# Three joints between the stages of a fused attention and feed-forward kernel, rearranged

## What was changed

There are changes at each of the three joints.

Ahead of gate: TensorE transposes the normalised first batch into four PSUM banks in step 72 of the attention, before the scale is known. The global maximum is taken by a TensorE transpose, a VectorE reduction of one row and a broadcasting matmul instead of by GpSimd. VectorE then rounds the turned batch from PSUM in four parts, ScalarE makes the high halves and VectorE the low ones directly in `XB[0]`, and the first product waits part by part. Banks are numbered from 4 on (`(k + 4) % 8`).

```diff
+                if s == 72:
+
+                    e.wait_ge(s_qn, 4)
+                    e.wait_ge(s_p, NU)
+                    for j in range(4):
+                        for k in range(4):
+                            t = e.transpose(PB[:, j, k * 128:(k + 1) * 128], XA[0][:, j, k * 128:(k + 1) * 128], id32[:])
+                    t.then_inc(s_tx, 1)
...
+            e.wait_ge(s_a, NU)
+            e.wait_ge(s_g, 1)
+            e.transpose(PB[0:1, 6, 0:128], gm[:, 14:15], id32[:]).then_inc(s_gt, 1)
+            e.wait_ge(s_gx, 1)
+            e.matmul(PB[:, 6, 128:129], ones[:], amr[0:1, 9:10], start=True, stop=True).then_inc(s_gb, 1)
...
-            e.wait_ge(s_ga, 1)
-            e.tensor_scalar(gm[:, 0:1], gm[:, 15:16], 1.0 / QMAX, 1e-12, ALU.mult, ALU.max).then_inc(s_g, 1)
+            e.wait_ge(s_gt, 1)
+            e.tensor_reduce(amr[0:1, 9:10], PB[0:1, 6, 0:128], AX.X, ALU.max).then_inc(s_gx, 1)
+            e.wait_ge(s_gb, 1)
+            e.tensor_scalar(gm[:, 0:1], PB[:, 6, 128:129], 1.0 / QMAX, 1e-12, ALU.mult, ALU.max).then_inc(s_g, 1)
...
-            e.wait_ge(s_g, 1)
-            e.partition_all_reduce(gm[:, 15:16], gm[:, 14:15], 128, bass.bass_isa.ReduceOp.max).then_inc(s_ga, 1)
...
+        def dve_first_levels(e):
+
+            def low(kk):
+                e.wait_ge(s_qh0, kk + 1)
+                e.tensor_tensor(XB[0][:, 1, :, kk, :], XI[:, :, kk * 128:(kk + 1) * 128], XB[0][:, 0, :, kk, :],
+                                ALU.subtract).then_inc(s_ql0, 1)
+
+            e.wait_ge(s_tx, 1)
+            for kk in range(4):
+                e.tensor_scalar(XI[:, :, kk * 128:(kk + 1) * 128], PB[:, 0:4, kk * 128:(kk + 1) * 128], gm[:, 1:2], None,
+                                ALU.mult).then_inc(s_qi0, 1)
+                if kk:
+                    low(kk - 1)
+            low(3)
...
         def act_gate(e):
             e.wait_ge(s_g, 4)
+            for kk in range(4):
+                e.wait_ge(s_qi0, kk + 1)
+                e.activation(XB[0][:, 0, :, kk, :], XI[:, :, kk * 128:(kk + 1) * 128], ACT.Copy).then_inc(s_qh0, 1)
```

```diff
                     e.wait_ge(s_ev, 4 * m + 4)
                     e.dma_start(chunk(g_d, m), flat(OB[m % 3][:])).then_inc(s_ob[m % 3], 16)
+                    if m == NC - 3:
+
+                        sp_load_levels(e, 0)
+                        sp_load_gate(e, 0)
+                        sp_load_gate(e, 1)
...
         def sp_up(e):
-            sp_load_levels(e, 0)
-            sp_load_gate(e, 0)
-            sp_load_gate(e, 1)
```

```diff
-                        e.wait_ge(s_gs, NC)
-                        e.wait_ge(s_prm, m)
-                        e.tensor_tensor(PR[:, r, :], GS[m % 2][:, r * 512:(r + 1) * 512], ob[:, r, :], ALU.mult).then_inc(s_prd, 1)
-                        e.wait_ge(s_prd, r + 1)
-                        e.tensor_reduce(amf[:, 4 * m + r:4 * m + r + 1], PR[:, r, :], AX.X, ALU.max, apply_absolute_value=True).then_inc(s_prm, 1)
+                        e.wait_ge(s_pr, NC + r)
+                        e.tensor_reduce(amf[:, 4 * m + r:4 * m + r + 1], SG[:, r * 512:(r + 1) * 512], AX.X, ALU.max,
+                                        apply_absolute_value=True).then_inc(s_prm, 1)
...
         def pool_up(e):
-            for m in range(NC - 1):
+            for m in range(NC - 2):
...
+            for m in (NC - 2, NC - 1):
+                e.wait_ge(s_gs, m + 1)
...
+                for r in range(4):
+                    e.wait_ge(s_ev, 4 * (NC + m) + r + 1)
+                    to = PR[:, r, :] if m == NC - 2 else SG[:, r * 512:(r + 1) * 512]
+                    t = e.tensor_tensor(to, GS[m % 2][:, r * 512:(r + 1) * 512], OB[(NC + m) % 3][:, r, :], ALU.mult)
...
+        def dve_chosen(e):
+
+            e.wait_ge(s_lv, 5 * NC)
+            e.tensor_reduce(gm[:, 14:15], amx[:, 0:NC], AX.X, ALU.max).then_inc(s_g, 1)
...
+        def pe_first_rows(e):
+
+            for o4 in range(4):
+                for a, wa in ((0, 0), (0, 1), (1, 0)):
+                    e.wait_ge((s_doh, s_dol)[a], o4 + 1)
+                    for j in range(4):
+                        e.matmul(bank[j][:].rearrange("p (r n) -> p r n", r=4), OH[0][:, a, o4, j * 128:(j + 1) * 128],
+                                 WD[:, :, 0, wa, o4, :], start=(o4 == 0 and a == 0 and wa == 0), stop=False)
...
+        def dve_first_product(e):
+
+            def low(r):
+                e.wait_ge(s_doh, r + 1)
+                e.tensor_tensor(OH[0][:, 1, r, :], OQ[0][:, r * 512:(r + 1) * 512], OH[0][:, 0, r, :], ALU.subtract).then_inc(s_dol, 1)
+
+            e.wait_ge(s_daq, 1)
+            e.wait_ge(s_dbq, 1)
+            for r in range(4):
+                q = slice(r * 512, (r + 1) * 512)
+                e.scalar_tensor_tensor(OQ[0][:, q], AQ[0][:, q], gm[:, 10:11], BQ[0][:, q], ALU.mult, ALU.mult).then_inc(s_doq, 1)
+                if r:
+                    low(r - 1)
+            low(3)
+            dve_gate_up(e, 1)
...
-            choose(e, "dve", one_dve, look_dve, s_lv, 5)
-
-            e.wait_ge(s_lv, 5 * NC)
-            e.tensor_reduce(gm[:, 14:15], amx[:, 0:NC], AX.X, ALU.max).then_inc(s_g, 1)
-            e.wait_ge(s_ga, 4)
...
+            choose(e, "dve", one_dve, look_dve, s_lv, 5, dve_chosen)
+
+            e.wait_ge(s_lm, 3)
             e.reciprocal(gm[:, 9:10], gm[:, 8:9]).then_inc(s_g, 1)
...
-            for m in range(6):
+            dve_first_product(e)
+            for m in range(1, 6):
                 dve_product(e, m)
```

More of the change, by code:

```diff
@@ L100, in build @@
         mh = sbuf(stack, "mh", [128, 4])
+        ones = sbuf(stack, "ones", [1, 128])
+        amr = sbuf(stack, "amr", [1, 10])
         W0 = sbuf(stack, "W0", [128, 12288], FP16)
@@ L171, in build @@
         s_da = sem("s_da")
+        s_tx = sem("s_tx")
+        s_gt = sem("s_gt")
+        s_gx = sem("s_gx")
+        s_gb = sem("s_gb")
         s_ld = sems("s_ld", 2)
@@ L190, in build @@
         s_qn = sem("s_qn")
+        s_qi0 = sem("s_qi0")
+        s_qh0 = sem("s_qh0")
+        s_ql0 = sem("s_ql0")
         s_qi = sem("s_qi")
@@ L209, in build @@
         s_pr = sem("s_pr")
-        s_prd = sem("s_prd")
         s_prm = sem("s_prm")
@@ L231, in build @@
         s_ga = sem("s_ga")
+        s_lm = sem("s_lm")
         st = stack.enter_context(ExitStack())
@@ L245, in build @@
         m4 = sbuf(st, "m4", [128, 4])
-        ones = sbuf(st, "ones", [1, 128])
         wsc = sbuf(st, "wsc", [128, 4, 4])
         amc = sbuf(st, "amc", [128, 9])
-        amr = sbuf(st, "amr", [1, 9])
         cun = sbuf(st, "cun", [128, 4, 4])
@@ L1184, in chunk, with xb_count @@
             return d[m // 3, :, (m % 3) * 2048:(m % 3 + 1) * 2048]
+        def xb_count(w, i):
+            return 8 * w + i // 2 + i % 2 if w == 0 or i % 2 else 8 + i // 2
         def sp_levels(e, i):
-            e.wait_ge(s_ql, i + 1)
+            if i == 0:
+                e.wait_ge(s_ql0, 4)
+                e.dma_start(xt_d[0], XB[0][:]).then_inc(s_xo[0], 16)
+                return
+            e.wait_ge(s_ql, i)
             if i >= 2:
@@ L1194, in sp_levels @@
                                   XC[:].rearrange("p a j d -> p (a j d)")).then_inc(s_xb[i % 2], 16)
-            e.wait_ge(s_xb[i % 2], 16 * (i // 2 + 1))
+            e.wait_ge(s_xb[i % 2], 16 * xb_count(0, i))
             e.dma_start(xt_d[i], XB[i % 2][:]).then_inc(s_xo[i % 2], 16)
@@ L1214, in sp_gate @@
         def sp_gate(e):
-            sp_levels(e, 0)
             e.wait_ge(s_g, 4)
@@ L1218, in sp_gate @@
             sp_job_load(e, 1)
+            sp_levels(e, 0)
             for i in range(B):
@@ L1222, in sp_gate @@
                 if i + 2 < B:
-                    e.wait_ge(s_qi, i + 1)
+                    if i == 0:
+                        e.wait_ge(s_tx, 1)
+                    else:
+                        e.wait_ge(s_qi, i)
                     e.dma_start(XA[i % 2][:], x1_d[i + 2]).then_inc(s_xl[i % 2], 16)
@@ L1236, in sp_gate @@
                     e.dma_start(chunk(g_d, m), flat(OB[m % 3][:])).then_inc(s_ob[m % 3], 16)
+                    if m == NC - 3:
+                        sp_load_levels(e, 0)
+                        sp_load_gate(e, 0)
+                        sp_load_gate(e, 1)
         def pe_product(e, w, i, ot):
             k = 12 * B * w + NO * i + ot
-            pk = bank[k % 8]
+            pk = bank[(k + 4) % 8]
+            first = w == 0 and i == 0 and ot == 0
             if ot == 0:
-                e.wait_ge(s_xb[i % 2], 16 * (8 * w + i // 2 + 1))
+                if not first:
+                    e.wait_ge(s_xb[i % 2], 16 * xb_count(w, i))
                 if i == 0:
@@ L1249, in pe_product @@
                 for wa, xa in THREE:
+                    if first and wa == 0:
+                        e.wait_ge((s_qh0, s_ql0)[xa], kk + 1)
                     t = e.matmul(pk[:].rearrange("p (j t) -> p j t", j=4), WT[w][:, ot, wa, kk, :], XB[i % 2][:, xa, :, kk, :],
@@ L1269, in act_evict @@
                     e.wait_ge(s_pr, n - 2 - NC)
```

(83 more changed lines are left out.)

11 lines of the change are left out of this document (2 added, 9 removed).

## What the kernel has to compute

```python
def act_qdq(x):                       # one scale for the whole tensor
    qmax = 2.0 ** 15 - 1.0
    scale = jnp.maximum(jnp.max(jnp.abs(x)) / qmax, 1e-12)
    return jnp.clip(jnp.round(x / scale), -qmax - 1.0, qmax) * scale
...
x = act_qdq(layernorm(x1))            # x1: x plus the attention
up = act_qdq(x @ lpbq_dequant(w_up).T)          # 512 -> 1536
gate = act_qdq(x @ lpbq_dequant(w_gate).T)      # 512 -> 1536
sig = fixed_qdq_u16(sigmoid(gate))
gate = act_qdq(gate * sig)
o = act_qdq(gate * up)
return x1 + o @ lpbq_dequant(w_down).T          # 1536 -> 512
```

## Where the time went without the edit

| | |
|---|---|
| time, median of 3 | 2434.16 us (2432.11 to 2439.43) |
| the profiled execution: its own time, and its span | 2446.6 us, 2444.7 us |
| TensorE (PE) busy | 2251.5 us, 92% |
| VectorE, ScalarE, GpSimd busy | 70%, 53%, 25% |
| chain that ended last | PE 78%, VectorE 7%, issue 6%, DMA 3%, GpSimd 3% |
| PE's wait ahead of gate (DMA of `XB` from `XC`) | 22.9 us |
| PE's wait ahead of up (DMA of `XB` from `xt_s`) | 8.2 us |
| PE's waits in down (VectorE's `OH`, line 1726) | 37.1 us in 2 waits, the longest 34.4 |
| end of the up stage | PE's last eviction ends at 1902.16; VectorE forms the last chunk's products in four tiles until 1906.4; the maximum over partitions starts at 1906.74 |
| maximum over partitions through TensorE, at the kernel's start | input ready at 15.60, result ready to use at 17.02 |

### Profiler output for the unedited kernel

The page is one execution under the profiler, slowest core; times in us unless marked ns, Lnnn a source line. Parts: engine busy times, 40 slices in busy tenths (PEclk is TensorE's granted clock), DMA queues, the critical chain, the costliest instruction groups (busy, mean ns, idle before and its releaser), DMA issues.

```text
span 2444.7 us, 32311 instructions
## 1 busy us (share of the span) xinstructions
PE 2251.5 (92%) x12763; PEld 1002.3 (41%) x12763; DVE 1712.5 (70%) x1750; ACT 1284.4 (53%) x1184; POOL 607.5 (25%) x432
## 2 busy tenths in 40 slices
PE   4698999999998759999999899999999499999999
PEld 2353343333433224444444344444444144444444
DVE  5466788887886646645553179888888797777772
ACT  3235454454543303322332288888887587777771
POOL 2463444444443201100110045444444000000000
PEclk9899999999999979999999999999999799999999
DMA  7443656465555656788876498777778365555551
GB/s 184 108 131 92 169 161 178 142 184 150 163 148 160 152 151 201 243 266 249 269 246 214 176 332 309 291 288 287 289 287 309 147 234 217 216 217 215 217 218 60
DMA packets 307913, 505.57 MB, mean 207 GB/s; under 512 B 208172, under 2 KB 210476, under 8 KB 270892
## 3 DMA queue, kind: packets, MB, share of 16 engines
q1 hardware_dynamic: 307756, 503.45, 62.8%
HBM read 248.83 MB, written 186.65 MB: 178 GB/s over the span
## 4 chain that ended last, share of the span: by engine, by line
PE 78%; DVE 7%; issue 6%; DMA 3%; POOL 3%; ACT 2%; SPq 2%; DVEq 0%; POOLq 0%; ACTq 0%
PE banks L1250 41%; PE banks L1647 19%; PE banks L535 5%; PE banks L577 4%; PE banks L516 2%; PE banks L554 2%; PE banks L594 1%; DVE MX L983 1%; PE banks L599 1%; PE banks L498 1%; DVE A L956 1%; POOL AH L1117 1%; PE banks L495 1%; POOL QW L1076 1%; DMA AH<-in_ctx 1%
## 5 line engine op out<-in xcount | busy, mean ns | idle before, releaser
L1647 PE MATMUL banks<-W,OH 128*128 128x512 f16 x2304 | 501.1, 381 | 37.1 <-DVE OH L1726 37.1
L1250 PE MATMUL banks<-XB,W 128*128 128x512 f16 x2304 | 500.3, 381 | 22.9 <-DMA XB<-XC 22.9
L1250 PE MATMUL banks<-XB,WT 128*128 128x512 f16 x2304 | 500.4, 381 | 8.2 <-DMA XB<-xt_s 8.2
L1270 ACT ACTIVATE OB<-banks,uns 128x512 f32<-128x512 f32 x384 | 254.3, 683 | 425.9 <-PE banks L1250 419.4
L1647 PEld LDWEIGHTS banks<-W,OH 128*128 128x128 f16 x2304 | 226.1, 98 | 312.1 <-issue 39.5
L1250 PEld LDWEIGHTS banks<-XB,W 128*128 128x128 f16 x2304 | 226.1, 98 | 297.1 <-DMA XB<-XC 23.4
L1250 PEld LDWEIGHTS banks<-XB,WT 128*128 128x128 f16 x2304 | 226.1, 98 | 282.5 <-DMA XB<-xt_s 8.7
L1515 POOL TENSOR_TENSOR PR<-GS,OB 128x2048 f32<-128x2048 f32 x47 | 225.4, 4795 | 274.3 <-ACT OB L1270 254.7
L1339 DVE TENSOR_REDUCE amx<-OB 128x1 f32<-128x2048 f32 x48 | 109.7, 2285 | 241.5 <-ACT OB L1270 241.5
L577 PE MATMUL banks<-XC,AH 128*128 128x512 f16 x768 | 182.9, 389 | 16.8 <-DVE RX L943 16.7
L535 PE MATMUL banks<-XD,WQ 128*128 128x512 f16 x768 | 187.2, 396 | 0.0
(11 more groups left out here) (213 smaller groups left out, 2832.8 us busy)
## 6 DMA issues: line engine op xcount, KB each, us to landing
g_s<-OB SPq DMA_DIRECT2D x48, 1024.0 KB, 5.7
GL<-g_s SPq DMA_DIRECT2D x48, 1024.0 KB, 8.2
up_s<-OB SPq DMA_DIRECT2D x48, 1024.0 KB, 4.9
XA<-up_s SPq DMA_DIRECT2D x32, 1024.0 KB, 9.3
gq_s<-GQ SPq DMA_DIRECT2D x48, 512.0 KB, 5.2
XD<-gq_s SPq DMA_DIRECT2D x48, 512.0 KB, 6.7
XA<-in_x SPq DMA_DIRECT2D x16, 1024.0 KB, 7.2
QW<-QE SPq DMA_DIRECT2D x128, 128.0 KB, 2.8
```

The costliest lines, as they stand in the source:

```text
L1250: t = e.matmul(pk[:].rearrange("p (j t) -> p j t", j=4), WT[w][:, ot, wa, kk, :], XB[i % 2][:, xa, :, kk, :], start=(kk == 0 and wa == 0 a ...
L1270: e.activation(OB[n % 3][:, r, :], bank[k % 8][:], ACT.Copy, scale=uns[:, 12 * w + ot:12 * w + ot + 1]).then_inc(s_ev, 1)
L1647: t = e.matmul(pk[:].rearrange("p (r n) -> p r n", r=4), OH[i % 2][:, a, ot, j * 128:(j + 1) * 128], WD[:, :, c, wa, o4, :], start=(ot == ...
```

## On the chip

The edit hardly moved the run time (-0.49%).

The changed kernel takes 2423.48 us (median of 15 runs, 2417.46 to 2433.56) against 2436.73 us (15 runs, 2427.72 to 2441.32) for the kernel before: ratio 0.9951, 95% interval 0.9941 to 0.9961. It is faster by 13.25 us, half of the 26.4 us that were forecast.

A forecast was written before the change was run, and what follows sets the result against it. TensorE was taken to bound all three feed-forward products, so only the gaps between them could shrink: 14 + 10.4 + 2 = 26.4 us off 2434.2 gives 2407.8 us, range 2401 to 2414.

The forecast's parts named there:

- Ahead of gate: Attention to gate: scale known near 877.0, first matmul near 878.6 instead of TensorE's restart at 892.55; 14 us less.
- Ahead of up: Gate to up: the 8.19 us wait goes, and the slow first matmuls, some 2.2 us; 10.4 us less.
- a restart at each of 48 chunks: In up, strongest contrary case: TensorE restarts for each chunk at 0.6 us, giving 2437 us; slower had chance 0.02.
- Ahead of down: Up to down: gains from the up tail and the scale's chain, less 0.7 us lost; net 2 us.
- products by tile: At up's end: forming products tile by tile ends the up tail some 1.5 us earlier.
- the scale's chain: Up to down: the 5.41 us behind VectorE's branch stays, now after the reduction, and hides this chain; 1.2 us less.
- down's earlier first matmul: In down: comes 8 us or more earlier but doesn't count, as TensorE waits again for the second batch's last chunk.
- the cost of the first chunk by tile: In down: first product occupies VectorE about 4.3 us before the next gate chunk instead of 2.3; 0.7 us lost.
- the other two gains of the third part: Up to down: up tail ending some 1.5 us earlier, and the scale's chain hidden behind the branch, 1.2 us.

## Afterwards

### Why the prediction was right in direction and wrong in size

The forecast was 2407.8 us (2401 to 2414), that is 26.4 us less: 14 ahead of gate, 10.4 ahead of up, 2 ahead of down. Measured were 2423.48 us against 2436.73 us, 13.25 us less: right in direction, half in size.

**The main cause of the measured outcome.** The gain comes from the first two joints: between VectorE's reduction and gate's first matmul 17.35 us became 3.67 us, and from gate's first to up's last matmul 1008.9 us became 1000.7 us (2 us of that gain are scatter, see below). The third joint gave 8.7 us back: from up's last matmul to TensorE's start on the last chunk of down's second batch, 75.3 us became 84.0 us. Almost all of that is GpSimd's price for going between tensor operations and maxima over partitions, which the change put on the critical chain twice. With the scale's small steps put back on VectorE the stretch was 79.7 us; with the last chunk's products back there too it was 75.7 us; and one tensor operation of 0.27 us on a single column, added to the kernel before ahead of its last maximum, made it 81.7 us, where a memset in that place left it at 75.5 us.

**Ahead of gate: 14 us, right.** The batch turned in advance, rounded from PSUM by quarters, and the maximum taken through TensorE were expected to bring gate's first matmul 14 us forward; it was 13.7 us.

**Ahead of up: 10.4 us forecast, 6.0 to 8.2 us measured.** The 8.19 us wait and the slow first matmuls went, as said. The 8.2 us are against a trace of before in which the granted clock at the start of gate and of up was low (0.71 and 0.70 of full speed in their first 10 us); two kernels with the same program up to up's end, at 0.84 to 0.85 and 0.77 to 0.78, needed 1006.8 and 1006.9 us instead of 1008.9, and against them the gain is 6.0 and 6.2 us. The forecast did name as a risk that up now starts before ScalarE has a gated chunk: it starts 4.5 us before ScalarE begins on one, where that was 2.4 us before. It left out that the DMA-issuing queue then spends 21.7 us on twelve transposing transfers for down, behind which the load of a gate chunk stands. ScalarE waited 9.3 us for it, evictions came late, and TensorE waited 2.37 us. The risk was priced as a restart at each of 48 chunks; it happened once. With the transfers spread over up's second batch the stretch was 996.2 us, 12.7 us less than in the trace of before and 10.6 and 10.7 us less than in the two others: with that wait removed too, about the forecast's 10.4 us are there.

**Ahead of down: a gain of 2 us forecast, a loss of 8.7 us measured. This is the step that failed.** It was said that products by tile end the up tail 1.5 us sooner, and that the scale's chain, moved to GpSimd, would be hidden by VectorE's 5.4 us way out of its branch, for 1.2 us. Neither had a term for the time that passes on GpSimd between a tensor operation and a maximum over partitions; it stood at nothing, without a reason. VectorE's work behind up's last matmul did end 2.1 us sooner (3.0 us behind it instead of 5.1). But in the changed trace the first maximum starts 5.5 us behind VectorE's last reduction, because a GpSimd product had ended just before, and the small step behind the second maximum starts 8.0 us behind it, which is longer than the branch takes. Behind up's last matmul the first maximum came 3.2 us later than before (8.5 us instead of 5.3), from it to the first values of down's first chunk it took 3.1 us longer (25.2 instead of 22.1), and from those to TensorE's start on the last chunk of the second batch 2.3 us longer: together the 8.7 us, but for rounding. The last chunk's products on GpSimd cost 4.0 us of the stretch and the small steps 4.3 us (75.7, 79.7 and 84.0 us). The price stood in the trace of the kernel before: the 4.67 us of "issue" ahead of the first maximum, with GpSimd's last tensor operation 5.8 us before it. The forecast took these us as something to be removed and didn't ask what they were, nor why the other maxima, which came 10.3 us or more behind the last tensor operation, had none of them. Rows of the kernel before:

```profile
873.02 1.01 POOL L1133 TENSOR_TENSOR rs<-rs,mh 128x4 f32<-128x4 f32 x1
...
879.87 0.38 POOL L1139 PARTITION_ALL_REDUCE gm<-gm  x1 [5.84 <-issue]
...
1906.74 0.93 POOL L1518 PARTITION_ALL_REDUCE arf<-amf  x1 [10.33 <-DVE amf L1492]
```

The Trainium skill, in "GPSIMD Engine Reference", section "Instruction dispatch", says that the first call of a freshly loaded GpSimd kernel pays a load of its code of "approximately 6 µs", with no instruction visible in the profile. The traces agree in size for the way to a maximum over a single column (5.84 to 5.93 us); over 194 columns it was 6.1 to 6.4 us, and the way back, 7.4 to 8.0 us, was longer. That code is loaded in these gaps no run here shows: they show the gaps, the pair of configuration instructions ahead of them, and that a memset brings neither.

**That down's earlier first matmul doesn't count: right.** With both of GpSimd's new tasks (the last chunk's products and the scale's small steps) put back on VectorE, down's first matmul came after 27.0 us of idle time instead of 34.4, and the stretch to the second batch's last chunk didn't shrink (75.7 against 75.3 us), since that chunk comes by VectorE and ScalarE. But the cost of the first chunk by tile was forecast as 0.7 us and measured 2.3 us: from the first `OQ` (the rounded product of down's first chunk) to TensorE's start on that last chunk it took 50.25 us with it (1895.50 to 1945.75) and 47.93 us before (1928.82 to 1976.75). In the changed kernel VectorE's step on the next gate chunk starts 4.57 us behind the first quarter of `OQ` instead of 2.26 us. The forecast had these numbers, 4.3 and 2.3, whose difference is 2.0 and not 0.7. With GpSimd's new tasks gone, the other two gains of the third part were there, at 1.0 us (the first maximum, behind up's last matmul) and 0.9 us (from it to the first `OQ`) instead of 1.5 and 1.2 us.

**What stays open.** The kernel that keeps only the first two joints took 2417.74 us (4 runs), 5.7 us less than the changed one, or 3.5 us less if each is taken against its own runs of before, where the stretch says 9. In the two traces the part behind VectorE's reduction for the first global maximum took 1546.5 us against 1556.9 us, 10.4 us less, while the attention stage ahead of it, whose program is the same in both, came out 4.6 us longer. Single executions of one kernel differ by up to 16 us, so the traces show the cost of the third part and these few medians don't fix its size. A version with the first two joints, the spread transfers and the third joint's reduction in the branch was not run.

### What to carry to other kernels

Before you move a small step to another engine, look at what that engine does just ahead of it and behind it: in this kernel a GpSimd tensor operation of a quarter of a microsecond next to a maximum over partitions cost 6 to 8 us, which vanished only where the next operation had to wait that long anyway. Don't take "issue" time ahead of an instruction in the chain of waits as free to remove: look for the same instruction elsewhere in the trace, where it has none, and ask what differs. And where the first consumer of a chain is brought forward, follow the producers to the last item that the consumer has to wait for: only what brings that one forward counts.

### What the runs showed of the hardware

- GpSimd's maximum over partitions starts 5.84 to 5.93 us behind the end of a tensor operation at the earliest when its input is a single column (6.1 to 6.4 us where it is 194 columns), and a tensor operation 7.4 to 8.0 us behind a maximum. The pair of configuration instructions runs as soon as the earlier operation has ended, before the wait for the semaphore: with 10.3 us between product and maximum the maximum came 0.14 us behind its input.
- A memset ahead of the maximum brings no such pause (0.08 us from start to start) and no pair of configuration instructions; memsets behind a maximum started 0.6 us after it.
- A maximum over 128 partitions through TensorE (transpose, reduction of one row, broadcasting matmul) took 1.5 us from the reduction's end to the next VectorE step (864.66 to 866.17).
- VectorE's way out of the branch took 4.9 to 5.0 us with its reduction inside the branch, and 5.2 to 6.0 us with the reduction behind it. Work of other engines can be hidden there, if it is shorter.
- TensorE's start on a stage isn't the same in each execution: with the same program, the granted clock in the first 10 us of up was 0.70 in one trace and 0.77 and 0.78 in two others, and in gate 0.71 against 0.84 and 0.85, together 2 us.
